# A two-layer graph network on one core: the node sums folded onto all 128 partitions

### Which function is being tuned?

```python
edge_index = stack([src, dst])                       # dst is sorted
# layer 1: agg = segment_sum(x[src], dst);  h = relu((x + agg) @ W1 + b1) @ W2 + b2
x = layernorm(x + L0(x, edge_index, W1, b1, W2, b2))
# layer 2: m = gelu(concat(x[src], edge_attr) @ W_msg + b_msg); agg = segment_sum(m, dst)
#          out = gelu(((1 + eps) * x + agg) @ W_upd + b_upd)
x = layernorm(x + L1(x, edge_attr, W_msg, b_msg, W_upd, b_upd, eps, src, dst))
```

### What was edited?

The sums of even nodes go to partitions 0 to 63 and those of odd nodes to partitions 64 to 127, at column node/2. The numbers that the one-hot is compared with are reordered, so that a window has 48 even nodes and then 48 odd ones, and the first node of a group is rounded down to an even one. The addition of a window becomes two of 48 columns each. The node product reads the sums in place, so the copy that stacked them and its tile are gone. The first filling of the sums and their rescaling for layer two are one ScalarE instruction each and not two. At the start come a few small operations for the rounded first nodes and the second table of numbers.

```diff
-        acc = sb("acc", [d, SWEEPS * BANK])
+        acc = sb("acc", [P, SWEEPS * HBANK])
-        stack = sb("stack", [P, REST * P])
...
+            nc.gpsimd.iota(iota_wi[:, :], pattern=[[1, 2], [2, HALF]], base=0, channel_multiplier=0
+                           ).then_inc(iota_made, 1)
...
-                for parity in range(2):
-                    last = nc.scalar.copy(nodes_of(c * pairs, pairs, parity), pair_half(x_ps[c % 2][:, 0:CF], parity))
-                last.then_inc(acc_started, 1)
+                nc.scalar.copy(nodes_of(c * pairs, pairs), x_ps[c % 2][:, 0:CF]).then_inc(acc_started, 1)
...
-            def stack_pair(s, j, groups, n):
-                act.wait_ge(s.acc_added, groups)
-                for parity in range(2):
-                    last = nc.scalar.copy(pair_half(stack[:, 0:n * P], parity), nodes_of(j, n, parity))
-                last.then_inc(s.nodes.stacked, 1)
...
-                for parity in range(2):
-                    last = nc.scalar.activation(nodes_of(j, n, parity), pair_half(wide_ps[:, 0:n * P], parity), ACT.Copy,
-                                                scale=one_eps[parity * d:(parity + 1) * d, 0:1])
-                last.then_inc(acc_set, 1)
+                nc.scalar.activation(nodes_of(j, n), wide_ps[:, 0:n * P], ACT.Copy, scale=one_eps[:, 0:1]
+                                     ).then_inc(wide_free, 1)
...
+            nc.vector.tensor_scalar(first_i[:, :], dst_raw[:, ::P], -2, None, ALU.bitwise_and).then_inc(first_even, 1)
+            dve.wait_ge(first_even, 1)
+            nc.vector.tensor_copy(first_f[:, :], first_i[:, :]).then_inc(first_as_f, 1)
...
-                at = acc[:, bass.ds(base, WINDOW)]
-                nc.vector.tensor_tensor(at, at, windows[h], ALU.add).then_inc(s.acc_added, 1)
+                for q in range(2):
+                    half = slice(q * d, (q + 1) * d)
+                    at = acc[half, bass.ds(base, HALF)]
+                    last = nc.vector.tensor_tensor(at, at, windows[h][:, q * HALF:(q + 1) * HALF], ALU.add)
+                last.then_inc(s.acc_added, 1)
...
-            def up(s, w, j, n):
-                pe.wait_ge(s.stacked, j + 1)
-                nc.tensor.matmul(wide_ps[:, 0:n * P], w[:, :], stack[:, 0:n * P], start=True, stop=True
-                                 ).then_inc(s.up_done, 1)
+            def up(s, w, j, groups, n):
+                pe.wait_ge(s.acc_added, groups)
+                alone(pe)
+                nc.tensor.matmul(wide_ps[:, 0:n * P], w[:, :], acc[:, bass.ds(j * P, n * P)], start=True, stop=True
+                                 ).then_inc(s.nodes.up_done, 1)
```

More of the change, by code:

```diff
@@ L67, in gnn_kernel @@
     SWEEPS = -(-n_nodes // BANK)
+    HALF = WINDOW // 2
+    HBANK = BANK // 2
     assert blocks == chunks * CHUNK and STEPS * STEP == n_groups and REST * P <= BANK // 2 and n_nodes % 2 == 0 and chunks == 7 and 2 * d == P and TB * P == tiles_pad and TB == 13
@@ L84, in gnn_kernel @@
         iota_f = sb("iota_f", [P, BANK])
+        iota_wi = sb("iota_wi", [P, WINDOW], I32)
+        iota_w = sb("iota_w", [P, WINDOW])
         ident = sb("ident", [P, P])
@@ L105, in gnn_kernel @@
         left_max = sb("left_max", [P, 1])
+        first_i = sb("first_i", [P, TB], I32)
+        first_f = sb("first_f", [P, TB])
         base_col = sb("base_col", [P, TB])
@@ L155, in two_banks @@
             return psum[:, k:k + 2, :].rearrange("p a b -> p (a b)")
-        windows = [bank(0)[0:d, 0:WINDOW], bank(1)[0:d, 0:WINDOW]]
+        windows = [bank(0)[0:d, 0:WINDOW], bank(1)[0:d, 0:WINDOW] ]
         eat_ps = [bank(2), bank(3)]
         msg_ps = [bank(4), bank(5)]
-        r_window_ps = bank(6)[0:d, :]
+        r_window_ps = bank(6)[0:d, 0:BANK]
         r_eat_ps = bank(7)[0:d, 0:P]
@@ L178, in gnn_kernel @@
         src_as_f, dst_as_f = sem("src_as_float"), sem("dst_as_float")
+        first_even, first_as_f = sem("first_even"), sem("first_as_float")
         src_t, src_copied = sem("src_transposed"), sem("src_copied")
@@ L217, in node_sems @@
             s = Names()
-            s.stacked = sem(f"n{n}_stacked")
             s.up_done = sem(f"n{n}_up_done")
@@ L229, in gnn_kernel @@
         NORM = 7
-        x1_t, x1t_ready, acc_set = sem("x1_transposed"), sem("x1t_ready"), sem("acc_set")
+        x1_t, x1t_ready, wide_free = sem("x1_transposed"), sem("x1t_ready"), sem("wide_psum_read_and_acc_set")
         y_summed, y_ready = sem("y_summed"), sem("y_ready")
@@ L404, in _ @@
                                     base=0, pattern=[[-1, P]], channel_multiplier=1).then_inc(ident_made, 1)
-            nc.gpsimd.iota(iota_i[:, :], pattern=[[1, BANK]], base=0, channel_multiplier=0).then_inc(iota_made, 1)
+            nc.gpsimd.iota(iota_i[:, :], pattern=[[1, 2], [2, HBANK]], base=0, channel_multiplier=0
+                           ).then_inc(iota_made, 1)
+            nc.gpsimd.iota(iota_wi[:, :], pattern=[[1, 2], [2, HALF]], base=0, channel_multiplier=0
+                           ).then_inc(iota_made, 1)
             nc.gpsimd.iota(taken_i[:, :, :].rearrange("p a b -> p (a b)"), pattern=[[2 * P, STEPS + 1], [0, STEP]],
@@ L461, in _, with nodes_of @@
                 copy_src(q)
[L463 to L467, removed]
+            def nodes_of(j, n):
+                return acc[:, bass.ds(j * P, n * P)]
             for c in range(chunks):
                 act.wait_ge(x_t, c + 1)
-                for parity in range(2):
-                    last = nc.scalar.copy(nodes_of(c * pairs, pairs, parity), pair_half(x_ps[c % 2][:, 0:CF], parity))
-                last.then_inc(acc_started, 1)
+                nc.scalar.copy(nodes_of(c * pairs, pairs), x_ps[c % 2][:, 0:CF]).then_inc(acc_started, 1)
             act.wait_ge(src_copied, 4)
-            def stack_pair(s, j, groups, n):
-                act.wait_ge(s.acc_added, groups)
-                for parity in range(2):
-                    last = nc.scalar.copy(pair_half(stack[:, 0:n * P], parity), nodes_of(j, n, parity))
-                last.then_inc(s.nodes.stacked, 1)
             def hidden(s, func, bias, j, n):
@@ L494, in hidden0 @@
             def hidden0(j, groups, n):
-                stack_pair(L[0], j, groups, n)
                 hidden(N0, ACT.Relu, b1_col[:, 0:1], j, n)
@@ L540, in hidden1 @@
             def hidden1(j, groups, n):
-                stack_pair(L[1], j, groups, n)
                 hidden(N1, ACT.Gelu_apprx_tanh, bupd_col[:, 0:1], j, n)
@@ L554, in _ @@
             nc.vector.memset(ln_eps[:, :], LN_EPS)
-            nc.vector.memset(acc[:, blocks * P:], 0.0)
+            nc.vector.memset(acc[:, blocks * P // 2:], 0.0)
             dve.wait_ge(src_landed, 48)
@@ L577, in _ @@
                                     ALU.subtract).then_inc(loc_made, 1)
-            dve.wait_ge(iota_made, 1)
+            dve.wait_ge(iota_made, 2)
             nc.vector.tensor_copy(iota_f[:, :], iota_i[:, :])
+            nc.vector.tensor_copy(iota_w[:, :], iota_wi[:, :])
             dve.wait_ge(taken_iota, 1)
@@ L586, in _ @@
             nc.vector.tensor_tensor(taken[:, :], taken[:, :], row_ps, ALU.is_gt).then_inc(taken_step, 1)
-            nc.vector.tensor_copy(base_row[:, :], row_ps).then_inc(base_row_made, 1)
+            nc.vector.tensor_scalar(base_row[:, :], row_ps, 0.5, None, ALU.mult).then_inc(base_row_made, 1)
             dve.wait_ge(taken_step, 2)
@@ L599, in make_onehot @@
                     onehot[:, h, :, :],
-                    iota_f[:, 0:WINDOW].rearrange("p (a n) -> p a n", a=1).to_broadcast([P, GROUP, WINDOW]),
+                    iota_w[:, :].rearrange("p (a n) -> p a n", a=1).to_broadcast([P, GROUP, WINDOW]),
                     dst_loc[:, bass.ds(tile_at(i, h), GROUP)].rearrange("p (g a) -> p g a", a=1)
@@ L605, in add_window @@
                 g = i * SLOTS + h
-                base = dve.value_load(base_row[0:1, bass.ds(g, 1)], min_val=0, max_val=n_nodes - 1)
+                base = dve.value_load(base_row[0:1, bass.ds(g, 1)], min_val=0, max_val=n_nodes // 2 - 1)
                 dve.wait_ge(s.windows_done[h], i + 1)
@@ L629, in _ @@
                                            op0=ALU.add, op1=ALU.mult).then_inc(left_step, 1)
-            for s, n in ((L[0].r_added, 1), (L[1].r_added, 1), (y_ready, 1), (N0.stored, 16), (N1.stored, 16)):
+            for s, n in ((L[0].r_added, 1), (L[1].r_added, 1), (y_ready, 1), (N0.stored, 16), (N1.stored, 16),
+                         (wide_free, 1)):
                 dve.nop().then_inc(s, n)
@@ L673, in body @@
                         dve.wait_ge(s.r_window, n_done + 1)
-                        at = acc[:, bass.ds(w * BANK, BANK)]
-                        nc.vector.tensor_tensor(at, at, r_window_ps, ALU.add).then_inc(s.r_added, 1)
+                        for q in range(2):
+                            half = slice(q * d, (q + 1) * d)
+                            at = acc[half, bass.ds(w * HBANK, HBANK)]
```

(21 more changed lines are left out.)

### What did one profiled run look like?

One profiled execution on the slowest core, in us unless ns is written; L12 is line 12 of the kernel. 1 busy time (PEld: TensorE's weight loads), 2 busy tenths in 40 slices (PEclk: granted clock), 3 DMA queues, 4 the chain that ended last, 5 costly groups with the idle time before them and its releaser, 6 DMA issues.

```text
span 4346.7 us, 37070 instructions
## 1 busy us (share of the span) xinstructions
PE 1939.6 (45%) x9730; PEld 1637.4 (38%) x9730; DVE 839.3 (19%) x1800; ACT 725.4 (17%) x1615; POOL 3243.4 (75%) x3330
## 2 busy tenths in 40 slices
PE   3233333333333333333345655555555555555555
PEld 2222222222222222222234544444444444444444
DVE  3111111111111111111111222222222222222222
ACT  1011111111111111111011222222222222222222
POOL 7777777777777777777767777777777777777776
PEclk7555555555655555555555555556555555555555
DMA  2111111111111111111112222222222222222221
GB/s 73 25 27 27 27 27 26 27 27 27 27 27 27 27 27 27 27 26 27 27 43 49 51 54 54 51 54 48 56 51 51 57 52 51 56 52 51 54 54 43
DMA packets 347501, 175.25 MB, mean 40 GB/s; under 512 B 272238, under 2 KB 294330, under 8 KB 347482
## 3 DMA queue, kind: packets, MB, share of 16 engines
q0 software_dynamic: 106304, 109.07, 11.2%
q1 hardware_dynamic: 241178, 65.96, 6.6%
HBM read 168.39 MB, written 6.41 MB: 40 GB/s over the span
## 4 chain that ended last, share of the span: by engine, by line
POOL 51%; issue 26%; DMA 10%; PE 9%; ACT 2%; DVE 2%; POOLq 0%; ACTq 0%; SPq 0%; DVEq 0%
POOL rows L416 51%; PE psum L798 7%; DMA rows<-msg_table,idx_ring 5%; DMA rows<-in_x,idx_ring 5%; DVE pre L745 1%; PE psum L849 1%; ACT msg L526 1%; ACT idx_ring L453 1%; ACT acc L505 1%; PE psum L861 0%; POOLq L293 0%; PE psum L901 0%; POOLq L255 0%; ACT acc L473 0%; PE psum L814 0%
## 5 line engine op out<-in xcount | busy, mean ns | idle before, releaser
L416 POOL DMA_INDIRECT rows<-in_x,idx_ring x1661 | 1640.0, 987 | 537.5 <-issue 529.2
L416 POOL DMA_INDIRECT rows<-msg_table,idx_ring x1661 | 1601.6, 964 | 549.8 <-issue 521.8
L798 PE MATMUL psum<-onehot,rows 128*64 128x96 f32 x3322 | 584.6, 370 | 1433.9 <-DMA rows<-in_x,idx_ring 1433.0
L798 PEld LDWEIGHTS psum<-onehot,rows 128*64 128x64 f32 x3322 | 524.5, 226 | 1492.2 <-issue 1452.4
L798 PE MATMUL psum<-onehot,msg 128*64 128x96 f32 x3322 | 583.1, 369 | 760.3 <-ACT msg L526 760.3
L798 PEld LDWEIGHTS psum<-onehot,msg 128*64 128x64 f32 x3322 | 523.1, 226 | 814.6 <-issue 774.2
L611 DVE TENSOR_TENSOR acc<-acc,psum 64x96 f32 x416 | 102.8, 247 | 2519.6 <-PE psum L798 2511.9
L901 PE MATMUL psum<-wedge_diag,eat 128*128 128x128 f32 x1664 | 378.6, 398 | 140.4 <-ACT eat L522 140.4
L901 PEld LDWEIGHTS psum<-wedge_diag,eat 128*128 128x128 f32 x1664 | 323.4, 290 | 218.9 <-ACT eat L522 218.9
L598 DVE TENSOR_TENSOR onehot<-iota_f,dst_loc 128x768 f32<-128x768 f32 x416 | 395.7, 951 | 31.2 <-issue 18.0
L745 DVE TENSOR_TENSOR pre<-psum,rows 128x512 f32<-128x512 f32 x208 | 143.8, 691 | 811.4 <-DMA rows<-msg_table,idx_ring 793.7
(11 more groups left out here) (78 smaller groups left out, 699.8 us busy)
## 6 DMA issues: line engine op xcount, KB each, us to landing
ea<-in_edge_attr SPq DMA_DIRECT2D x207, 256.0 KB
rows<-in_x,idx_ring POOLq DMA_INDIRECT x1661, 2.4
rows<-msg_table,idx_ring POOLq DMA_INDIRECT x1661, 2.4
out<-result SPq DMA_DIRECT2D x48, 64.0 KB
msg_table<-y SPq DMA_DIRECT2D x47, 64.0 KB, 1.6
nodes<-in_x SPq DMA_DIRECT2D x6, 448.0 KB, 6.5
src_raw<-in_src SPq DMA_DIRECT2D x1, 768.0 KB
dst_raw<-in_dst SPq DMA_DIRECT2D x1, 768.0 KB
```

The lines of the kernel that those rows point to most:

```text
L416: pool.indirect_dma_start(out=rows[:, h, k * d:(k + 1) * d], out_offset=None, in_=table, in_offset=bass.IndirectOffsetOnAxis(ap=idx_ring[: ...
L798: last = nc.tensor.matmul(windows[h], rhs[:, h, k * d:(k + 1) * d], onehot[:, h, k, :], start=k == 0, stop=k == n - 1)
```

### How fast was the old version?

| | |
|---|---|
| time, median of 3 | 4373.47 us (4369.81 to 4374.01) |
| span of the profiled execution | 4346.7 us |
| GpSimd busy | 3243.4 us (75%) |
| TensorE matmuls busy | 1939.6 us (45%) |
| VectorE busy | 839.3 us (19%) |
| ScalarE busy | 725.4 us (17%) |
| chain that ended last | GpSimd 51%, issue 26%, DMA 10%, TensorE 9% |

### Did it help?

Change in run time: +0.81%.

The changed kernel takes 4409.76 us (median of 4 runs, 4397.38 to 4410.76) against 4371.64 us before in the same series: a ratio of 1.0081 with a 95% interval of 1.0066 to 1.0095. It is slower by 38 us. Forecast were 4391 us and a range up to 4404 us, so the direction was right and the size was half of the measured one.

A forecast was written before the change was run, and what follows sets the result against it. The prediction took GpSimd's gathers to bound the kernel. It summed 4373.5 + 21 (later one-hots) - 1.6 (stacking at the layer ends) = 4393 us, with the start changing by well under 1 us, and took 4391 us, range 4374 to 4404.

The forecast's parts named there:

- what ScalarE saves is in the shadow of the gathers: Both layers: one copy of sums instead of two, no stacking inside the loops and one rescaling save no time behind GpSimd's gathers.
- A later one-hot stretches the gather that starts under it: Both layers: a gather starting during a one-hot takes 1.09 or 1.33 us, against 0.94 to 0.95 us undisturbed.
- the delay of the second addition: VectorE, both loops: two half adds start the one-hot 0.07 to 0.15 us later; 0.1 us taken, costing 21 us.
- a later one-hot costs about one for one, in 210 one-hots: Both layers: a later one-hot overlaps the following gather by about as much more, in some 210 of 416 one-hots.
- the rule: Both layers: each delay of the one-hot lengthens the gather about one for one, in some 210 of 416 one-hots.
- Two readings behind the rule: About one of four layer-two one-hots stretches a gather; a stretched gather ends about half a microsecond after the one-hot.
- The two ends of a layer: Where the last sums are stacked, 0.84 us of copies and a hand-over are on the path; both give back about 1.6 us.
- The strongest way to the other side: Second half add hides behind the first, one-hots start as before, stacking and start gains remain: 4370 us; chance of faster 0.09.

### Why the prediction had the right sign and half the size

Forecast were 4391 us, at most 4404 us; measured were 4409.76 us. The main cause of the measured loss: the second half addition on VectorE starts the next one-hot comparison 0.27 us later, and the one-hot, which reads two operands from SBUF, then holds up the gather that follows it on GpSimd for longer. With one of the two half additions left out, the changed kernel took 4360.47 us. With one operand of layer one's one-hots in PSUM its gathers took 951 ns with and without the change (they were 987 and 1009 ns), and the change cost 12.5 us (4303.93 to 4316.43 us) instead of 38 us. So some 25 us of the loss are that hold in layer one. The rest lies in layer two, whose one-hots were left alone there: its gathers took 972 ns without and 981 ns with the change, 14.8 us over 1661 gathers. That it is the same hold there was not tried by a run of its own, but the gathers that start under a one-hot of layer two end 0.81 to 0.83 us after it as in layer one.

- **GpSimd bounds both layers, and what ScalarE saves is in the shadow of the gathers: right.** ScalarE's busy time fell by 80 us. In ten kernels with spans of 4303 to 4449 us the span less GpSimd's busy time stayed between 1103.3 and 1108.9 us: the gathers' own durations carry the differences.
- **A later one-hot stretches the gather that starts under it: right in kind.** Two half additions in the old layout took 4391.83 us; an idle copy of 64x192 ahead of a whole addition 4398.82 us; the whole change 4409.76 us. From the group's first matmul to the one-hot these had 3.23, 3.29 and 3.40 us, against 3.13 us before. The Trainium skill, "SBUF — State Buffer", section "Who interferes with whom", says that a VectorE instruction with two SBUF inputs contends with a GpSimd instruction that reads SBUF, and one with at most one such input, outside its two-port modes, does not. The traces agree: with one input of the one-hots in PSUM the gathers, which read their indices from SBUF, took 951 ns in the mean against 987 ns.
- **The term that was mis-sized is the delay of the second addition, put at 0.07 to 0.15 us and taken as 0.1 us for 21 us: it is 0.27 us.** The estimate counted fewer columns in each addition and a second start; no measured pair stood behind it. With both halves on the same 64 partitions of the old layout, the delay was indeed 0.10 us and the time 4391.83 us, close to the forecast of 4391. There the second addition starts 0.07 us before the end of the first (two of 0.20 us in 0.33 us), and the one-hot 0.05 us before the end of the pair in the median. In the change the halves go to different partitions: the second starts 0.01 us after the end of the first, so the pair takes 0.41 us, and the one-hot starts 0.03 us after its end. With both halves on partitions 64 to 127 the pair took 0.33 us, the one-hot again started 0.03 us after its end, and the time was 4395.82 us. So about half of the missing 0.17 us is the step from the lower to the upper partitions between the two additions, half the step back to the one-hot on all 128.
- **That a later one-hot costs about one for one, in 210 one-hots: too steep for the measured delay.** Delays of 0.10, 0.16, 0.19 and 0.27 us cost 19, 26, 22 and 38 us, where the rule gives 21, 34, 40 and 57 us. With the right delay the forecast's own sum would have come to 4429 us, 19 us too much, so the two errors in part cancel. Why a longer delay costs less than in proportion no run shows. Two readings behind the rule were off as well: in the trace of before 84 of the 208 one-hots of layer two stretched a gather, not one of four (with 156 in layer one these are 240), and a stretched gather ended 0.81 to 0.83 us after the one-hot, not half a microsecond.
- **The two ends of a layer, where the stacking copies stood, give back 1.6 us: too much by a little.** From the start of the last addition to the node product it was 1.18 and 1.17 us with the stacking and is 0.55 and 0.52 us without it, 1.3 us for both ends.
- **The strongest way to the other side, that the second addition hides behind the first: it did not.** Each half addition took 0.20 us, and in the change the second started only when the first was through.

What stays open: a copy, and then an addition, of 0.85 us ahead of layer one's additions should, if a gather under way is never held, have moved the one-hots past the start of the gathers and gained time. Both lost it, at 4447.6 and 4450.1 us, with gathers of 1039 ns. In each of the two, 136 of the 141 gathers that started up to 0.5 us before a one-hot standing directly behind such work were held to the end of that one-hot, but none of those that started 0.86 us before it, and none of the 46 that started before a one-hot that found VectorE idle. In the kernel before no gather that started before a one-hot was held by it, not even the 17 of layer two that started while the addition ahead of the one-hot was running. So standing behind other work is not enough by itself. The Trainium skill, "SBUF — State Buffer", section "Who interferes with whom", says: "Issue order, not op shape, decides who blocks." By the recorded starts these gathers were first and yet were held. That a one-hot queued behind long work makes its claim before its recorded start would fit, but no run separates that. How the 12.5 us of layer two divide was not tried either.

### What carries over to other kernels?

Where GpSimd's gathers bound a kernel, as here, a VectorE instruction is not free merely because VectorE is idle 80% of the time: find the instructions with two SBUF operands, and see in the timeline which gathers start under them. Giving such an instruction an operand in PSUM took the hold away and was worth 1.6% here (4303.93 against 4370.44 us). A change of layout that splits one small instruction into two should be priced by a measured pair on those partitions, and not by the columns that each half saves.

### What did the runs show of the hardware that was not expected?

- Two additions of 64x48 took 0.33 us together when both wrote the same partitions and 0.41 us when the first wrote partitions 0 to 63 and the second 64 to 127; a single one takes 0.20 us. So the second started 0.07 us before the end of the first in the one case and 0.01 us after it in the other.
- The one-hot, on partitions 0 to 127, started 0.05 us (median) before the end of a pair of additions on partitions 0 to 63, and 0.03 us after the end of an addition on partitions 64 to 127. It is not the way from partitions 0 to 63 to 64 to 127 within one addition: behind an addition of that kind a second one on the same partitions started 0.07 us before its end.
- In the kernel before, all but one of the 239 gathers that started 0.05 to 0.74 us into a one-hot ended 0.81 to 0.83 us after it, whatever their start (the other 1.06 us after), and no gather that started before a one-hot was held by it. Behind a VectorE operation of 0.85 us, a gather that had started 0.26 us before its one-hot was held in the same way, to 0.83 us after it.
